# Embedding, scan and mixture of experts in one program: fetches of routed tiles five ahead, the expert table in six pieces, and the shared items of a segment over 18 scan steps

## The edit

Fetched rows get six buffers instead of three, and results four instead of two, so that a tile's fetch is issued five tiles ahead instead of two. The computation of the expert table and the row list, one block on VectorE after the last shared item, is cut into six pieces that stand between the last twelve `hidden` entries; the table of experts and the tile count are finished in the second piece and have a semaphore of their own, and the list of rows to fetch is finished in the sixth. In the plans the logits of a segment move from steps 10 to 16 of the next segment to step 31, the transposes ahead of them end at step 14 in text segments, and the shared items are placed from step 14 to 34 with 18 steps for the eight of each kind instead of 15.

```diff
 RING = 10
 BANKS = 3
 WBUF = 3
+XBUF = 6
+YBUF = 4
...
-BEHIND = {"ytrans": (6, 8), "norm2": (8, 13), "second": (10, 16), "up": (15, 30), "gate": (16, 31), "mix": (17, 32)}
+BEHIND = {"ytrans": (6, 8), "norm2": (8, 13), "second": (10, 14), "logits": (31, 32), "up": (14, 32), "gate": (15, 33), "mix": (16, 34)}
 LATER = {"gather": (8, 13), "embed_next": (14, 30)}
...
-         ("rank1", 1), ("hidden", 12), ("tables", 1), ("down_last", 3), ("first_tile", 1), ("down_last", 1)]
+         ("rank1", 1), *[("hidden", 2), ("tables", 1)] * 6, ("down_last", 3), ("first_tile", 1), ("down_last", 1)]
...
-            out["second"] = [("x2trans", p, k) for k in range(nk)] + [("logits", p)]
+            out["second"] = [("x2trans", p, k) for k in range(nk)]
+            out["logits"] = [("logits", p)]
...
-        xg = sb("xg", [P, 3, DR], where=route_mem)
+        xg = sb("xg", [P, XBUF, DR], where=route_mem)
...
-        ry = sb("ry", [P, 2, D], where=route_mem)
+        ry = sb("ry", [P, YBUF, D], where=route_mem)
...
-                    a["out"], bass.IndirectOffsetOnAxis(ap=aim[:, j:j + 1], axis=0), ry[:, j % 2, :], None,
+                    a["out"], bass.IndirectOffsetOnAxis(ap=aim[:, j:j + 1], axis=0), ry[:, j % YBUF, :], None,
                     bounds_check=TOKENS + SPARE - 1, compute_op=ALU.add).then_inc(y_out, 16)
...
-            pool.wait_ge(experts_ready, 1)
+            pool.wait_ge(fetch_ready, 1)
             pe_has_read(pool, ("up3", SEGS - 1, NSH * KH - 1))
             pool.wait_ge(gated_ready, SEGS * NSH * KH)
             for part, (t0, t1) in enumerate(PARTS):
                 pool.wait_ge(scattered[part], 16 * TOPK * (t1 - t0))
 
             def fetch_tile(j):
-                if j >= 3:
-                    pool.wait_ge(xgt_full, j - 2)
-                    pool.wait_ge(share_ready, j - 2)
-                    pool.wait_ge(aim_ready, j - 2)
+                if j >= XBUF:
+                    pool.wait_ge(xgt_full, j - XBUF + 1)
+                    pool.wait_ge(share_ready, j - XBUF + 1)
+                    pool.wait_ge(aim_ready, j - XBUF + 1)
                 pool.indirect_dma_start(
-                    xg[:, j % 3, :], None, sorted_x, bass.IndirectOffsetOnAxis(ap=fetch[:, j:j + 1], axis=0),
-                    bounds_check=BLANKS + P - 1, oob_is_err=False).then_inc(xg_in[j % 3], 16)
-
-            fetch_tile(0)
-            fetch_tile(1)
+                    xg[:, j % XBUF, :], None, sorted_x, bass.IndirectOffsetOnAxis(ap=fetch[:, j:j + 1], axis=0),
+                    bounds_check=BLANKS + P - 1, oob_is_err=False).then_inc(xg_in[j % XBUF], 16)
+
+            for j in range(XBUF - 1):
+                fetch_tile(j)
             pool.wait_ge(h_out, 16 * 2 * B)
 
             def tile(j):
-                pool.wait_ge(xg_in[j % 3], 16 * (j // 3 + 1))
-                nc.gpsimd.tensor_copy(aim[:, j:j + 1], xg[:, j % 3, D:D + 1]).then_inc(aim_ready, 1)
-                if j + 2 < RT:
-                    fetch_tile(j + 2)
+                pool.wait_ge(xg_in[j % XBUF], 16 * (j // XBUF + 1))
+                nc.gpsimd.tensor_copy(aim[:, j:j + 1], xg[:, j % XBUF, D:D + 1]).then_inc(aim_ready, 1)
+                if j + XBUF - 1 < RT:
+                    fetch_tile(j + XBUF - 1)
                 if j:
                     put(j - 1)
 
             def finish(j):
                 put(j - 1)
-                for i in range(j, min(j + 2, RT)):
-                    pool.wait_ge(xg_in[i % 3], 16 * (i // 3 + 1))
+                for i in range(j, min(j + XBUF - 1, RT)):
...
+                        pe_has_read(act, ("logits", s - 1))
...
-                if y >= 2:
-                    act.wait_ge(y_out, 16 * (y - 1))
-                nc.scalar.activation(ry[:, y % 2, :], psum[:, 7, 0:D], ACT.Identity,
+                if y >= YBUF:
+                    act.wait_ge(y_out, 16 * (y - YBUF + 1))
+                nc.scalar.activation(ry[:, y % YBUF, :], psum[:, 7, 0:D], ACT.Identity,
                                      scale=share[:, 0, y:y + 1]).then_inc(ry_ready, 1)
...
-            def find_rows():
+            def find_rows(part):
 
                 start0, end0 = upto[0][:, :, 0], upto[0][:, :, NT - KT]
                 start1, end1 = upto[1][:, :, 0], upto[1][:, :, KT]
-                v.tensor_tensor(offset[:, :], end1, start0, ALU.subtract)
...
-                v.tensor_copy(fetch[:, :], row_of[:, :])
-                link(v.tensor_scalar(tile_code[:, :], tile_code[:, :], float(E - 1), None, ALU.min))
-                link(v.tensor_copy(tile_expert[:, :], tile_code[0:1, :]))
-                link(v.tensor_scalar(tile_code[:, :], tile_code[:, :], -1.0, float(E), ALU.mult, ALU.add))
-                v.tensor_copy(tile_count[:, :], eend[0:1, E - 1:E]).then_inc(experts_ready, 1)
+                if part == 0:
+                    v.tensor_tensor(offset[:, :], end1, start0, ALU.subtract)
+                    link(v.tensor_tensor(turn[:, :], start1, end0, ALU.subtract))
+                    link(v.tensor_tensor(etiles[:, :], offset[:, :], turn[:, :], ALU.subtract))
+                    link(v.tensor_tensor(over[:, :, :], etiles[:, :].unsqueeze(2).to_broadcast([P, E, CT]),
+                                         tile_marks[:, :, :], ALU.is_gt))
+                    link(v.tensor_reduce(etiles[:, :], over[:, :, :], AX.X, ALU.add))
+                    link(v.tensor_tensor_scan(eend[:, :], ones[:, 0:E], etiles[:, :], 0.0, ALU.mult, ALU.add))
+                elif part == 1:
+                    v.tensor_copy(tile_count[:, :], eend[0:1, E - 1:E])
+                    link(v.tensor_tensor(past[:, :, :], tile_ids[:, :, :], eend[:, :].unsqueeze(1).to_broadcast([P, RT, E]),
+                                         ALU.is_ge))
+                    link(v.tensor_reduce(tile_code[:, :], past[:, :, :], AX.X, ALU.add))
+                    link(v.tensor_scalar(tile_code[:, :], tile_code[:, :], float(E - 1), None, ALU.min))
+                    v.tensor_copy(tile_expert[:, :], tile_code[0:1, :]).then_inc(experts_ready, 1)
+                elif part == 2:
+                    dve.wait_ge(experts_ready, 1)
+                    v.tensor_scalar(tile_code[:, :], tile_code[:, :], -1.0, float(E), ALU.mult, ALU.add)
+                    link(v.tensor_tensor(estart[:, :], eend[:, :], etiles[:, :], ALU.subtract))
+                    v.scalar_tensor_tensor(offset[:, :], estart[:, :], -float(P), start0, ALU.mult, ALU.add)
+                    link(v.tensor_tensor(here[:, :, :], tile_ids[:, :, :],
+                                         estart[:, :].unsqueeze(1).to_broadcast([P, RT, E]), ALU.is_ge))
+                    link(v.tensor_tensor(here[:, :, :], here[:, :, :], past[:, :, :], ALU.subtract))
+                    link(v.tensor_tensor(there[:, :, :], here[:, :, :], offset[:, :].unsqueeze(1).to_broadcast([P, RT, E]),
+                                         ALU.mult))
...
+                else:
+                    v.tensor_reduce(row_end[:, :], here[:, :, :], AX.X, ALU.add)
+                    link(v.tensor_tensor(row_of[:, :], row_of[:, :], row_turn[:, :], ALU.add))
+                    link(v.tensor_tensor(row_end[:, :], row_end[:, :], row_of[:, :], ALU.is_gt))
+                    link(v.tensor_scalar(row_of[:, :], row_of[:, :], lines[:, 0:1], -float(BLANKS), ALU.subtract, ALU.add))
+                    link(v.tensor_tensor(row_of[:, :], row_of[:, :], row_end[:, :], ALU.mult))
+                    link(v.tensor_scalar(row_of[:, :], row_of[:, :], lines[:, 0:1], float(BLANKS), ALU.add, ALU.add))
+                    v.tensor_copy(fetch[:, :], row_of[:, :]).then_inc(fetch_ready, 1)
```

More of the change, by code:

```diff
@@ L106 @@
     {"embed": (0, 5), "norm1": (5, 9), "xtrans": (6, 10), "zproj": (10, 12), "bcproj": (12, 13), "softplus": (11, 14),
-     "delta": (14, 16), "ytrans": (6, 8), "norm2": (10, 13), "second": (12, 16), "up": (15, 30), "gate": (16, 31), "mix": (17, 32),
+     "delta": (14, 16), "ytrans": (6, 8), "norm2": (10, 13), "second": (12, 16), "logits": (31, 32), "up": (14, 32), "gate": (15, 33), "mix": (16, 34),
      "gather": (9, 14), "embed_next": (16, 30)},
@@ L191, in schedule @@
         "down": [("down", last - 1, k) for k in range(2, KT)], "first_tile": [("first_tile",)],
-        "rank0": [("rank", 0)], "choose1": [("choose", 1)], "rank1": [("rank", 1)], "tables": [("tables",)],
+        "rank0": [("rank", 0)], "choose1": [("choose", 1)], "rank1": [("rank", 1)], "tables": [("tables", n) for n in range(6)],
         "hidden": [(x, last, j) for j in range(NSH * KH) for x in ("up", "gate")],
@@ L350, in embed_scan_moe @@
         rgT = sb("rgT", [P, 2, KH, P], where=route_mem)
-        ry = sb("ry", [P, 2, D], where=route_mem)
+        ry = sb("ry", [P, YBUF, D], where=route_mem)
         aim = sb("aim", [P, RT], I32, route_mem)
         share = sb("share", [P, 2, RT], where=route_mem)
-        used = 3 * DR + 2 * KD * P + 4 * HID + 2 * D + 3 * RT
+        used = XBUF * DR + 2 * KD * P + 4 * HID + YBUF * D + 3 * RT
```

(32 more changed lines are left out.)

## The computation

```python
h = concatenate([image_tokens(x), text_tokens(x_txt)], axis=1)      # 4 x (37 + 512) x 256
h = h + selective_scan(layernorm(h))     # 16 states for each of 256 channels
h = h + ffn(layernorm(h))

def ffn(x):                               # 8 experts, 2 shared ones, top 2
    shared = sum(silu(xf @ sw1[i].T) * (xf @ sw3[i].T) @ sw2[i].T for i in range(2))
    logits = xf @ router_w.T + expert_bias
    rw, sel = top_k(logits, 2)
    rw = softmax(rw)                      # weight of each chosen expert
    out = shared
    for e in range(8):                    # hidden width 512
        out += combine[:, e, None] * (silu(xf @ w1[e].T) * (xf @ w3[e].T) @ w2[e].T)
    return out
```

## Where the time went without the edit

| | before |
|---|---|
| time, median of 3 runs | 732.35 us |
| the profiled execution: its own time, its span | 733.05 us, 731.2 us |
| busy: PE, DVE, ACT, POOL | 85%, 55%, 36%, 55% |
| scan, window 190 to 270 us: PE, DVE, POOL busy | 79.03, 62.59, 51.24 us of 80 |
| end of the scan, window 350 to 414 us: PE busy | 57.05 us of 64 |
| after the scan, window 414 to 486 us: PE busy | 57.04 us of 72 |
| routed tiles, window 560 to 640 us: PE busy, DMA share, granted clock | 79.28 us of 80, 0.80, 1.00 |
| a wait of the chain for a scatter into the sorted rows, at 458.54 us | 2.43 us |
| routed tiles run | 39 |

### Its profile

One profiled execution on the slowest core, in us unless ns is written; L12 is line 12 of the kernel. 1 busy time (PEld: TensorE's weight loads), 2 busy tenths in 40 slices (PEclk: granted clock), 3 DMA queues, 4 the chain that ended last, 5 costly groups with the idle time before them and its releaser, 6 DMA issues.

```text
span 731.2 us, 10293 instructions
## 1 busy us (share of the span) xinstructions
PE 621.4 (85%) x3124; PEld 418.9 (57%) x3124; DVE 399.6 (55%) x771; ACT 262.8 (36%) x548; POOL 404.0 (55%) x387
## 2 busy tenths in 40 slices
PE   3763977887899998999699899568999999998992
PEld 2521524542444644336333564468998999897991
DVE  4347687899667996899969754601111211111110
ACT  0356446545545455553445121011222222222220
POOL 3117668665956655685658367523455545553552
PEclk9975676898599996999799999879999999999997
DMA  6035764223151332417100084446887888777782
GB/s 161 1 85 99 183 210 88 67 61 85 21 113 25 77 76 31 103 29 153 35 1 1 1 264 166 159 162 193 234 250 220 227 232 249 225 224 218 193 243 30
DMA packets 36856, 94.95 MB, mean 130 GB/s; under 512 B 6950, under 2 KB 21926, under 8 KB 31168
## 3 DMA queue, kind: packets, MB, share of 16 engines
q1 hardware_dynamic: 24382, 77.67, 36.9%
q0 software_dynamic: 10592, 15.86, 11.0%
q10 hardware_dynamic: 1826, 0.73, 0.4%
HBM read 65.82 MB, written 12.47 MB: 107 GB/s over the span
## 4 chain that ended last, share of the span: by engine, by line
PE 55%; DMA 10%; DVE 10%; issue 9%; POOL 9%; ACT 5%; SPq 1%; POOLq 0%; DVEq 0%; ACTq 0%
PE psum L941 13%; PE psum L899 13%; PE psum L952 8%; DMA xg<-sorted_x,fetch 5%; POOL sorted_x L679 5%; PE psum L778 4%; PE psum L909 3%; DVE ring L1233 3%; PE psum L762 3%; DVE ring L1216 3%; DMA out<-ry,aim 2%; ACT psum L1012 1%; PE psum L845 1%; POOL ring L645 1%; PE psum L885 1%
## 5 line engine op out<-in xcount | busy, mean ns | idle before, releaser
L645 POOL TENSOR_TENSOR ring<-ring,c_rows 128x512 f32<-128x512 f32 (+1 forms) x144 | 175.2, 1223 | 77.0 <-DVE ring L1233 63.0
L1233 DVE TENSOR_TENSOR_SCAN ring<-psum,after_image,ring 128x512 f32<-128x512 f32 x128 | 163.6, 1279 | 38.4 <-ACT psum L1012 34.9
L941 PEld LDWEIGHTS psum<-xgT,wr 128*128 128x128 f32 x1248 | 146.6, 193 | 2.8 <-ACT xgT L1159 0.7
L941 PE MATMUL psum<-xgT,wr 128*128 128x128 f32 x1248 | 146.8, 276 | 0.5 <-ACT xgT L1159 0.5
L1492 DVE TENSOR_TENSOR rgT<-rsilu,psum 128x512 f32<-128x512 f32 x39 | 26.8, 688 | 182.5 <-PE psum L941 182.5
L627 POOL DMA_INDIRECT out<-ry,aim x39 | 62.0, 1589 | 114.9 <-ACT ry L1151 88.6
L1012 ACT ACTIVATE psum<-repeated,a_neg 128x512 f32<-128x512 f32 (+1 forms) x160 | 97.6, 628 | 35.0 <-DVE ring L1233 34.9
L1216 DVE TENSOR_TENSOR ring<-repeated,psum 128x512 f32<-128x512 f32 x128 | 84.8, 663 | 1.4 <-issue 1.4
L952 PE MATMUL psum<-w2r,rgT 128*128 x312 | 75.5, 385 | 4.6 <-issue 3.0
L899 PE MATMUL psum<-x2T,w1s 128*128 128x512 f32 (+1 forms) x160 | 73.5, 586 | 2.6 <-DVE tanh_h L1354 2.6
L909 PE MATMUL psum<-w2s,gated 128*128 128x256 f32 (+1 forms) x288 | 67.4, 390 | 3.5 <-POOL gated L688 2.5
(11 more groups left out here) (181 smaller groups left out, 682.9 us busy)
## 6 DMA issues: line engine op xcount, KB each, us to landing
wr<-in_w SPq DMA_DIRECT2D x41, 1024.0 KB, 5.5
repeated<-steps_in SPq DMA_DIRECT2D x32, 512.0 KB, 8.4
c_rows<-bc_rows SPq DMA_DIRECT2D x16, 256.0 KB, 3.7
w2r<-in_w SPq DMA_DIRECT2D x8, 512.0 KB, 9.3
out<-h_all SPq DMA_DIRECT2D x4, 512.0 KB
repeated<-steps_in SPq DMA_DIRECT2D x8, 148.0 KB, 3.3
w1s<-in_sw SPq DMA_DIRECT2D x1, 1024.0 KB, 11.2
w3s<-in_sw SPq DMA_DIRECT2D x1, 1024.0 KB, 11.6
```

The source lines that it names most:

```text
L645: nc.gpsimd.tensor_tensor(r, r, c, ALU.mult).then_inc(hc_ready, 1)
L941: last = nc.tensor.matmul(psum[:, bank, m * P:(m + 1) * P], wr[:, j % WBUF, g, k, m * P:(m + 1) * P], xgT[:, j % 2, k, :], start=(k == 0), ...
L1233: v.tensor_tensor_scan(r, decay[i % 2][:, 0:len(js) * WIDTH[s]], r, start, ALU.mult, ALU.add).then_inc(state_ready, 1)
```

## Measured

The edit saved 1.1% of the run time.

The changed kernel takes 725.23 us (median of 6 runs, 723.35 to 735.59) beside 735.08 us for the kernel before in the same runs: ratio 0.989, interval 0.985 to 0.994. By the ratio that is 8 us (the medians lie 9.9 apart), about half of the 16 forecast, and the time lies just above the range of 706 to 725. The forecast reckoned from 732.35 us for the kernel before; from there the ratio gives 724.5 us, so the size of the gain is what missed, and not the edge of the range. Timed again beside the first four experiments it took 726.38 us, ratio 0.991 (0.987 to 0.995).

A forecast was written before the change was run, and what follows sets the result against it. TensorE, nearly always busy, was taken to bound the scan; in the routed tiles it also waited for fetched rows. Fetches 11, table 4 and scan 1 us off 732.35 gave about 716 us, range 706 to 725.

The forecast's parts named there:

- the writes: Routed tiles: accumulating writes, one at a time on the fetches' queue, give back 6 us; only in the slower case.
- the scan: Scan: same TensorE work placed elsewhere, logits leaving a TensorE-bound stretch, shared items reaching a VectorE-bound one; 1 us gain.
- Fetches five ahead instead of two: Routed tiles: three more periods for fetched rows to land; nearly all of 11 us back.
- the third tile: Routed tiles: one of five waits for rows, where the clock was also low; adds about 1.4 us.
- The expert table in pieces: Before the first tile: weight loads start some 20 us earlier, gone by the last scatter; about 4 us gain.
- the way to the other side: Scan and routed tiles: gate waits, worse TensorE order and writes give 738 us; slower by over 1% had chance 0.03.
- the wait for the gate: Scan, four segment starts: down product waits some 2 us each, 8 us; slower by over 1% had chance 0.03.
- TensorE's order: Scan: order gets worse by as much again as the gate's 8 us; slower by over 1% had chance 0.03.

The follow-up runs named there:

- the first four experiments: Changed kernel again 726.38 us; new plans alone in the kernel before 735.54; old plans in the changed kernel 722.27; changed kernel with two writes in flight 717.78.

## Afterwards

### Why the prediction was right in direction and wrong in size

**The main cause.** The change frees TensorE's loop of the routed tiles, and much of that gain is lost again in two places, the steps of the forecast that failed: it put the writes at nothing, and the scan at a gain of 1 us. The results are added into memory one write at a time, and these writes fall behind the faster loop; and the new plans make the scan itself some 6 us longer. With the writes spread over two tensors, so that two can be in flight (which leaves the odd tiles' results out of the output), the changed kernel took 717.78 us where it takes 726.38 beside it. With the old plans put back into it, it took 722.27 us.

**Fetches five ahead instead of two: 11 us forecast, 14 measured.** The forecast said that a wait for fetched rows costs 1.9 us, five times, and 1.4 more at the third tile. The loop from the first routed product to the last fell from 222.7 to 208.7 us, and in every trace with six buffers it is 208.7, with TensorE busy for 200.00 of the 200 us from 500 to 700 (193.45 before). The mechanism was right, and the term a little too small: not only the tiles with a wait for rows were late. Of the 38 periods from tile to tile eleven were longer than 5.6 us before, and one is with the change. The depth alone does it: put alone into the kernel before it gives the same 208.7. Part of the miss elsewhere is hidden by these 3 us more, which is luck.

**The expert table in pieces: 4 us forecast, 4 measured.** The weight loads start some 20 us ahead of the last scatter (460.42 and 480.08) instead of together with it (469.14 and 469.07). From the last scatter to the first routed product it takes 13.2 us, 17.3 before. With the depth alone, the table undivided, it took 17.4, and with depth, pieces and the old plans 12.4. Beside the new plans less of it is due to the pieces: with these plans alone and the table undivided it took 14.5, since the longer scan had moved the scatters ahead of the loads. The last scatter landed in 6.57 us beside three loads of 1 MB, and in 2.69 us without them; the six scatters issued just behind the loads at 460.42 us now landed in 6.4 to 6.8 us, and nothing waited for them. The Trainium skill, page "DMA: Bandwidth & Descriptors" (section "Latency and other measured facts"), says that the fixed cost of a DMA is mostly the round trip to the memory, and that it is smaller when the memory is less loaded. The two landings above agree in direction; whether their difference of 3.9 us is that round trip or a wait for the shared DMA engines, no run shows.

**The writes: nothing in the sum, 5 to 10 us measured.** The forecast had named them only as part of the way to the other side, at 6 us. A write is issued when the one before has landed. Landing (3.7 to 6.1 us, median 3.9, before; up to 7.65 in the first trace of the changed kernel) and the 0.9 us up to the next one come to less than a tile's 5.52 us most times, but to 6 to 8.6 us in some. In the kernel before such a late landing could hold up GpSimd, which also issues the fetches, and so showed as a wait of TensorE for fetched rows. That was so in two of the five waits, 1.0 and 1.1 us long: GpSimd stood 2.93 and 3.35 us until writes of 5.04 and 5.46 us had landed, and issued the fetch behind them some 0.8 us later than at the regular pace (an estimate from the issue times). Another of the five, 1.4 us, was a fetch issued in time that itself took 7.12 us (median 3.5). With the fetches ahead TensorE goes on, the backlog of results is bounded by four buffers, and the writes have to work it off at the end. The last write was issued 12.9 us after the start of the last tile before; with the change 22.5 and 17.7 us in two traces, and with two in flight 10.4. Counted with the writes, from the first routed product to the last write's issue, the routed part fell by 4 and 9 us (235.6 before; 231.2 and 226.4), not by 14. The wait itself can't simply go: two tiles can hold the same token, once for each of its two experts. The Trainium skill, page "DMA: Bandwidth & Descriptors" (section "Rules for kernel authors"), says that an accumulating DMA reads its bytes and writes them later, that another write landing between is lost, and that one waits for the earlier DMA's semaphore; no run here tried it on one tensor.

**The scan: 1 us of gain forecast, some 6 us of loss measured.** The forecast argued that TensorE's work is only placed elsewhere and counted its sum. From the first text scan to the first scatter the new plans take 347.3, 347.6, 349.5 and 349.6 us in four traces; the old ones take 343.6, 341.5 and 341.5. The part of it behind the first text segment repeats closely, with 269.3 us in three of the four and 267.5 in the one with the plans alone, and 264.0 to 264.3 with the old plans. The forecast was right that the shared items gain by reaching into the stretch where VectorE is the slower engine: the middles of the segments became shorter, by 1.8 to 4.0 us. The step that failed is that the work moved later meets the first down product of the next segment. That product needs the last gated item, and VectorE's addition of its result stands in the fixed order ahead of the next scan. In the changed kernel VectorE waited 4.91, 6.09 and 4.67 us there behind the second, third and fourth text segment (nothing, nothing and 0.72 with the old plans), while TensorE did the logits and then a down product of 5.41, 5.93 and 5.19 us (3.72, 3.69 and 3.69), at a granted clock of 0.68, 0.62 and 0.71 (1.00). These three products alone are 5.4 us longer. Putting the logits back early does not mend it: with the spread over 18 steps kept, the kernel took 732.98 us, no faster than the one before, and that stretch took 352.9 us. So the spread costs with either place of the logits; the late logits with the old spread were not run. The forecast had this as a rival, at 8 us for the wait for the gate and as much again for TensorE's order, but with a chance of a few per cent for the whole of it and no part of it in the sum.

**The sum by stages.** In the second trace of the changed kernel: 6.1 in the scan, 0.3 in the scatters, -4.1 before the first tile, -14.0 in the loop, +4.8 in the writes: -6.9 us. The ratios of 0.989 and 0.991 are 8 and 7 us. The traces' spans differ by less, 4.2 us, since this execution's start to the first text scan was 2.7 us longer. It was longer by 2.6 to 7.2 us in all seven other traces, also in the one with the new plans alone and in the one with the depth alone, and no run shows why.

What stays open: why the granted clock falls at the start of a segment with the new plans, where TensorE is not idle before it in the changed kernel. Nor did the place that the logits left gain: the granted clock there, in the fourth text segment, is 0.50 over 368 to 373 us with the new plans and 0.50 over 367 to 372 with the old ones. And whether the two remedies add up, as no kernel had both the old plans and two writes in flight.

### What to carry to other kernels

Where an engine in a fixed order both fetches and writes back, a wait for the fetch can be a late write in disguise, as two of five were here. So before deepening the fetch, compare the period of the serialized write (landing and the gap to the next issue) with the period that the loop will have, by its slow landings and not by its median. And work that is moved to the end of a stage should be held against the first thing of the next stage that needs it and what stands behind that in the order of the other engines, not against the engine's total.

### What the runs showed of the hardware

The same down product of 16 matrix products took 3.69 us at a granted clock of 1.00, and 5.93 and 6.66 us at 0.59 and 0.54. In the changed kernel the clock fell to 0.77 and then 0.59 (of the levels 2.4 and 1.2 GHz, in part each) over 328 to 338 us, while TensorE was busy for all of the 10 us, in good part with logits, products of 8 columns. In the kernel with early logits it was 0.54 over 415 to 422 us, behind an idle time of 3.02 us. Accumulating indirect writes of 128 rows landed in 3.8 us at the least, 4.5 at the median and 7.2 at most in the second trace of the changed kernel; with two in flight those into the output landed in 3.6, 4.0 and 5.6 us, and those into the other tensor in 3.7, 3.8 and 6.6. The last scatter of 128 rows landed in 6.6 and 6.7 us where three weight loads began with it (two traces), and in 2.4 to 2.9 us in the six others.
